# An edge loop of a graph network: how many steps ahead rows are gathered, records fetched and one-hots made

## The chip, the cores and the metric

The kernel runs on one core of a Trainium2 chip. Its time is that of one execution on the device in microseconds (us). Five engines work side by side and meet through semaphores: PE (TensorE, matmuls), DVE (VectorE), ACT (ScalarE), POOL (GpSimd, which here also issues the indirect transfers) and SP (SyncE, which issues direct transfers). Every engine runs its own instructions in the order in which they are written.

## What is computed

A layer norm, one message-passing layer over 1250 nodes and 40000 edges, then a layer norm and a mixture of 8 experts (top 2). The change lies in the edge part:

```python
pd0 = p0[edge_dst]
ip1 = jnp.einsum('eum,eum->eu', p1[edge_dst], p1[edge_src]) / 3.0
s0 = jnp.concatenate([pd0, pd0, ip1], axis=-1)
...
w = ssp(edge_attr @ W_f1) @ W_f2 * (ssp(s0 @ W_s1) @ W_s2)
w1, w2, w3, w4 = jnp.split(w, 4, axis=-1)
x0e, x1e = split_irreps(x[edge_src])
out0 = w1 * x0e * sh0[:, None] + w4 * (jnp.einsum('eum,em->eu', x1e, sh1) / jnp.sqrt(3.0))
out1 = w2[:, :, None] * x0e[:, :, None] * sh1[:, None, :] + w3[:, :, None] * x1e * sh0[:, None, None]
out = jax.ops.segment_sum(merge_irreps(out0, out1), edge_dst, num_segments=old_x.shape[0])
```

`ssp` is softplus less ln 2. In the kernel the node that receives an edge's message is named by the input `src`, the node that sends it by `dst`.

## The kernel before

Three stages follow one another: `prepare` (node products, and the edges sorted by groups of 125 receiving nodes), `edges` (the loop that the change touches, from about 208 to 1416 us), and `ffn` (routing and experts, to the end at 2029 us).

`edges` runs over 166 steps of 256 edges, each as two tiles of 128. Every engine has a function `body(s)` that holds its part of one turn, and within one turn the engines work on different steps. The offsets in the bodies set how far ahead each piece is. For body s, in the order in which each engine runs it:

- **POOL** (lines 615 to 664): the two products v of step s (`vectors`, L645, 128x384 each), two indirect transfers that fetch the rows of the sending nodes for step s+5 (`gather`, L636, 128 rows of 896 numbers each), two that fetch the edges' records for step s+9 (`records`, L625). Ahead of the first body it issues records of steps 0 to 8 and gathers of steps 0 to 4: 28 transfers.
- **ACT** (L771 to L850): `filters(s+1, 0)` (fs, L796 and L798, copies out of PSUM), `transposed(s+5)` (ohT and recT, L817 and L818), `rounded(s+2)` (zc, L789), `inner(s+3)` (ipT, L811), `filters(s+1, 1)`, `terms(s+1, 0)` (L805), `softplus(s+3)` (soft, L779 to L784), `terms(s+1, 1)`, and last `onehots(s+7)` (off, L826, and oh, L830).
- **PE** (L852 to L945): `sums(s-1, 1)` (L916, L917), `filters(s+1, 0)` (L904, L907), `transposes(s+5)` (one-hots and records, L860, L861), `receivers(s+4)` (L870), `inner(s+3)` (L878, L879), `filters(s+1, 1)`, `hidden(s+3)` (L890 to L895), `sums(s, 0)`.
- **DVE** (L666 to L769): `split(s+1)` (z, L701), `weights(s)` (w, L681, two tiles), `products(s+3)` (prod, L688, the first reader of the gathered rows), `total(s-1)` (acc, L696), `halves(s+3)` (pair, L732), `softplus(s+2)` (ssp, L707), then `dot1`, `scalars`, `dot2`, `outputs` and `fourth` of step s.

Rows have 6 buffers (V), records and one-hots 10 (R), the transposed ones 5 (U). A producer waits until the step that last used its buffer is done: `gather` for `u_ready` and `term_ready`, `records` for `out1_done` and `oh_ready`. `transposes` waits for the one-hot of its own step:

```python
pe.wait_ge(rec_landed[s % U], 32 * (s // U + 1))
pe.wait_ge(S["oh_ready"], s + 1)
wait(pe, S["recT_ready"], s)
```

ACT's `filters` waits for PE's (`f_ps`), ACT's `softplus` for PE's `hidden` (`hid_done`).

Of the kernel before, what the change touches and what calls it, by code (L numbers as in the profile page):

```python
# [55 lines left out]
def wait(eng, sem, value):  # L56

    if isinstance(value, int) and value <= 0:
        return
    eng.wait_ge(sem, value)  # L60
# [476 lines left out]
def edges(nc, a, keep, scratch):  # L537
# [4 lines left out]
    with ExitStack() as ctx:  # L542
# [48 lines left out]
        def exists(s):  # L591
            return 0 <= s < STEPS

        def iterations(body):
            for s in range(-9, STEPS + 1):
                body(s)

        def group_of(eng, s):
            return eng.value_load(keep["step_group"][0:1, s:s + 1], min_val=0, max_val=G - 1)

        @block.sync
        def _(sp):
            def tables(s):
                k = s % U
                g = group_of(sp, s)
                wait(sp, S["hid_done"], s - U + 1)
                sp.dma_start(q0s[k][:, :, :].unsqueeze(1).bitcast(F32),
                             keep["tab"][:, bass.ds(g, 1), :, 3 * MUL:4 * MUL].bitcast(F32)).then_inc(q0_landed[k], 16)

            def body(s):  # L610
                if exists(s + 5):
                    tables(s + 5)
            iterations(body)

        @block.gpsimd
        def _(pool):
            for k in range(R):
                pool.memset(rec[k][:, :, REC:2 * HID], 0.0).then_inc(S["pad_set"], 1)
            pool.wait_ge(S["pad_set"], R)

            def records(s):
                wait(pool, S["out1_done"], 2 * (s - R + 1))
                wait(pool, S["oh_ready"], s - R + 1)
                for t in range(2):
                    pool.indirect_dma_start(  # L625
                        out=rec[s % R][:, t, 0:REC], out_offset=None, in_=a["rec"],
                        in_offset=bass.IndirectOffsetOnAxis(ap=keep["ids"][:, 2 * s + t:2 * s + t + 1], axis=0)
                    ).then_inc(rec_landed[s % U], 16)

            def gather(s):  # L630
                k = s % V
                pool.wait_ge(rec_landed[s % U], 32 * (s // U + 1))
                wait(pool, S["u_ready"], s - V + 1)
                wait(pool, S["term_ready"], 6 * (s - V + 1))
                for t in range(2):
                    pool.indirect_dma_start(  # L636
                        out=rows[k][:, t, :], out_offset=None, in_=scratch["rows"],
                        in_offset=bass.IndirectOffsetOnAxis(ap=rec[s % R][:, t, B_ID:B_ID + 1].bitcast(I32), axis=0)
                    ).then_inc(rows_landed[k], 16)

            def vectors(s, t):
                k = s % V
                pool.wait_ge(S["w_ready"], 2 * s + t + 1)
                wait(pool, S["out1_done"], 2 * s + t - 1)
                pool.tensor_tensor(v3[:, t, :, :], rows[k][:, t, 4 * MUL:ROW].rearrange("p (m u) -> p m u", m=3),  # L645
                                   w[:, t, MUL:2 * MUL].unsqueeze(1).to_broadcast([128, 3, MUL]),
                                   ALU.mult).then_inc(S["v3_ready"], 1)

            def body(s):
                vectors(s, 0)  # L650
                vectors(s, 1)
                if exists(s + 5):
                    gather(s + 5)
                if exists(s + 9):
                    records(s + 9)
            for s in range(2):
                records(s)
            for s in range(5):
                gather(s)
                records(s + 2)  # L660
            for s in range(7, 9):
                records(s)
            for s in range(STEPS):
                body(s)

# [105 lines left out]
        @block.scalar  # L771
        def _(act):
            act.preload_act_table_set("natural_log_exp_and_others")
            act.wait_ge(S["rows_set"], 8)

            def softplus(s):
                act.wait_ge(S["hid_done"], s + 1)
                wait(act, S["ssp_ready"], s)
                act.activation(soft[:, :], ps_hi[:, 0:2, :].rearrange("p a b -> p (a b)"), ACT.Abs  # L779
                               ).then_inc(S["abs_ready"], 1)  # L780
                act.wait_ge(S["abs_ready"], s + 1)
                act.activation(soft[:, :], soft[:, :], ACT.Exp, scale=-1.0).then_inc(S["exp_ready"], 1)
                act.wait_ge(S["exp_ready"], s + 1)
                act.activation(soft[:, :], soft[:, :], ACT.Ln, bias=keep["half"][:, :], scale=0.5).then_inc(S["ln_ready"], 1)  # L784

            def rounded(s):
                act.wait_ge(S["ssp_ready"], s + 1)
                wait(act, S["z_ready"], s)
                act.activation(zc[:, :], ssp[:, :], ACT.Copy, scale=sign[:, :]).then_inc(S["zc_ready"], 1)  # L789

            def filters(s, t):
                c = s % R
                n = 2 * s + t
                wait(act, S["w_ready"], n - 1)
                act.wait_ge(S["f_ps"], n + 1)
                act.activation(fs[:, t, 0:2 * MUL], ps_f[:, 0:2 * MUL], ACT.Copy,  # L796
                               scale=rec[c][:, t, SH:SH + 1]).then_inc(S["fs_ready"], 1)
                act.activation(fs[:, t, 2 * MUL:4 * MUL], ps_f[:, 2 * MUL:4 * MUL], ACT.Copy).then_inc(S["fs_ready"], 1)  # L798

            def terms(s, t):  # L800
                k, c = s % V, s % R
                act.wait_ge(rows_landed[k], 32 * (s // V + 1))
                wait(act, S["dot2_ready"], s - 1)
                for m in range(3):
                    act.activation(term[s % 2][:, m, t, :], rows[k][:, t, (4 + m) * MUL:(5 + m) * MUL], ACT.Copy,  # L805
                                   scale=rec[c][:, t, SH + 1 + m:SH + 2 + m]).then_inc(S["term_ready"], 1)

            def inner(s):
                act.wait_ge(S["ip_ps"], s + 1)
                wait(act, S["hid_done"], s)  # L810
                act.activation(ipT[:, :, :], ps_hi[:, 2:4, :], ACT.Copy, scale=1.0 / 3.0).then_inc(S["ip_ready"], 1)  # L811

            def transposed(s):
                k = s % U
                act.wait_ge(S["tr_done"], s + 1)
                wait(act, S["hid_done"], s - U + 1)
                act.activation(ohT[k][:, :, :], ps_tr[0:NG, 1:3, :], ACT.Copy).then_inc(S["ohT_ready"], 1)  # L817
                act.activation(recT[k][:, :], ps_tr[0:3 * HID, 0, :], ACT.Copy).then_inc(S["recT_ready"], 1)  # L818

            def onehots(s):  # L820
                c = s % R
                act.wait_ge(rec_landed[s % U], 32 * (s // U + 1))
                wait(act, S["oh_ready"], s)
                g = group_of(act, s)
                for t in range(2):
                    act.activation(off[:, t:t + 1, :], keep["iota"][:, bass.ds(g, 1), :], ACT.Square, scale=-1.0,  # L826
                                   bias=rec[c][:, t, A_ID:A_ID + 1]).then_inc(S["off_ready"], 1)
                act.wait_ge(S["off_ready"], 2 * s + 2)
                wait(act, S["tile_summed"], 2 * (s - R + 1))
                act.activation(oh[c][:, :, :], off[:, :, :], ACT.Relu, scale=-1.0, bias=1.0).then_inc(S["oh_ready"], 1)  # L830

            def body(s):
                if exists(s + 1):
                    filters(s + 1, 0)
                if exists(s + 5):
                    transposed(s + 5)
                if exists(s + 2):
                    rounded(s + 2)
                if exists(s + 3):
                    inner(s + 3)  # L840
                if exists(s + 1):
                    filters(s + 1, 1)
                    terms(s + 1, 0)
                if exists(s + 3):
                    softplus(s + 3)
                if exists(s + 1):
                    terms(s + 1, 1)
                if exists(s + 7):
                    onehots(s + 7)
            iterations(body)  # L850

        @block.tensor  # L852
# [837 lines left out]
```

## Time and profile before

| | |
|---|---|
| median of 3 runs | 2033.65 us (2032.16 to 2038.35) |
| the profiled execution | 2030.58 us, its span 2028.9 us |
| PE busy | 1887.0 us, 93% of the span |
| DVE busy | 1622.4 us, 80% |
| ACT busy | 1496.9 us, 74% |
| POOL busy | 1085.4 us, 53% |
| first w to last w of the edge loop | 242.7 to 1415.5 us |

A step in what follows is the time from one w on DVE to the next. Starts are counted from the start of the span. A matmul's end is modelled, so a busy PE is not PE at its peak; a figure in brackets behind a row is the idle time of the engine just before it and what ended it.

### The profile page before, as it was taken

The page shows a single profiled execution, that of the slowest core. Times are in us where ns is not written, and L with a number is a line of the kernel's source. Part 1 is how long each engine was busy: PE and PEld are TensorE (multiplying, and loading weights), DVE is VectorE, ACT ScalarE, POOL GpSimd, SP SyncE. Part 2 cuts the span into 40 slices and gives each one's busy share as a digit, 9 for nine tenths or more (in the row PEclk, how much of TensorE's full clock was granted, in tenths as well). Part 3 has the DMA queues.
Part 4 walks back from the last instruction along what each step waited for, and adds up shares of the span by engine and source line. Part 5 has one row for each costly group of instructions (what it writes and reads, how often), then busy time and mean ns, then how long its engine had stood idle before and what let it go on. Part 6 is the DMA issues. An engine that isn't in the chain of part 4 may idle for free. (4 is left out here: it accounts for less than half of the span.)

```text
span 2028.9 us, 40922 instructions
## 1 busy us (share of the span) xinstructions
PE 1887.0 (93%) x11147; PEld 1410.8 (70%) x11147; DVE 1622.4 (80%) x3904; ACT 1496.9 (74%) x4160; POOL 1085.4 (53%) x1094
## 2 busy tenths in 40 slices
PE   1777599999999999999999999998869999999997
PEld 1466366666666666666666666665669888988896
DVE  8966399999999999999999999999446444644462
ACT  2987599999999999999999999997435444544452
POOL 0000788888888888888888888884001111111110
PEclk9988799999999999999999999999979999999999
DMA  2011444555444444454444555551266777777773
GB/s 77 14 32 40 145 152 152 155 156 157 154 153 153 151 154 157 154 157 153 154 151 151 158 155 156 154 153 56 89 222 209 247 234 241 233 235 237 253 225 94
DMA packets 116412, 318.17 MB, mean 157 GB/s; under 512 B 17462, under 2 KB 66931, under 8 KB 116189
## 3 DMA queue, kind: packets, MB, share of 16 engines
q0 software_dynamic: 43232, 172.97, 28.3%
q1 hardware_dynamic: 70155, 141.42, 21.0%
q8 instruction: 96, 1.57, 0.3%
q10 hardware_dynamic: 2802, 1.17, 0.3%
q14 instruction: 127, 1.04, 0.2%
HBM read 277.04 MB, written 17.20 MB: 145 GB/s over the span
## 5 line engine op out<-in xcount | busy, mean ns | idle before, releaser
L625 POOL DMA_INDIRECT rec<-in_rec,ids x332 | 345.9, 1042 | 101.2 <-DVE feat L745 94.5
L636 POOL DMA_INDIRECT rows<-node_rows,rec x332 | 323.5, 974 | 78.0 <-issue 77.6
L645 POOL TENSOR_TENSOR v<-rows,w 128x384 f32<-128x384 f32 x332 | 328.5, 1017 | 31.8 <-DVE w L681 28.9
L916 PE MATMUL ps_sum<-feat,oh 128*125 128x512 f32 x664 | 340.4, 594 | 2.9 <-DVE w L737 2.9
L805 ACT ACTIVATE term<-rows,rec 128x128 f32<-128x128 f32 x996 | 323.6, 392 | 0.0
L745 DVE SCALAR_TENSOR_TENSOR feat<-feat,rec,v 128x128 f32<-128x128 f32 x996 | 287.2, 339 | 0.1
L1576 PE MATMUL ps_h<-xT,w 128*128 128x256 f32 x1920 | 250.0, 286 | 1.3 <-DVE w L1513 1.3
L1477 ACT ACTIVATE gate<-ps_h,raw 128x256 f32<-128x256 f32 (+1 forms) x136 | 58.5, 431 | 260.6 <-PE ps_h L1576 149.9
L1576 PEld LDWEIGHTS ps_h<-xT,w 128*128 128x128 f32 x1920 | 239.1, 190 | 14.7 <-issue 10.2
L904 PE MATMUL ps_f<-w,z 64*128 64x512 f32 x664 | 242.2, 444 | 2.0 <-issue 1.9
L907 PE MATMUL ps_s<-w,z 64*128 64x512 f32 x664 | 242.3, 444 | 0.0
L917 PEld LDWEIGHTS ps_sum<-w,oh 128*125 128x125 f32 x664 | 124.9, 188 | 161.0 <-issue 161.0
L1425 POOL DMA_INDIRECT out_x<-y,token x27 | 48.5, 1795 | 329.6 <-ACT y L1468 290.1
L681 DVE TENSOR_TENSOR w<-ps_s,fs 128x512 f32<-128x512 f32 x332 | 211.6, 675 | 0.0
L796 ACT ACTIVATE fs<-ps_f,rec 128x256 f32<-128x256 f32 x332 | 154.8, 466 | 60.3 <-PE ps_f L904 60.3
L688 DVE TENSOR_TENSOR prod<-ps_a,rows 128x768 f32<-128x768 f32 x166 | 156.2, 941 | 18.9 <-DMA rows<-node_rows,rec 12.1
L870 PE MATMUL ps_a<-tab,ohT 125*128 x664 | 159.8, 363 | 0.0
L878 PE MATMUL ps_hi<-ident,pair 128*128 128x128 f32 x664 | 140.5, 293 | 3.3 <-DVE ssp L707 3.1
L878 PEld LDWEIGHTS ps_hi<-ident,pair 128*128 128x128 f32 x664 | 100.5, 191 | 43.6 <-issue 39.9
L879 PE MATMUL ps_hi<-ident,prod 128*128 128x128 f32 x664 | 128.9, 276 | 0.0
L904 PEld LDWEIGHTS ps_f<-w,z 64*128 64x128 f32 x664 | 97.9, 185 | 43.4 <-issue 4.0
L1598 PE MATMUL ps_y<-w,act_a 128*128 128x512 f32 x480 | 127.4, 401 | 0.0
(282 smaller groups left out, 4368.6 us busy)
## 6 DMA issues: line engine op xcount, KB each, us to landing
raw<-in_wc SPq DMA_DIRECT2D x136, 769.0 KB, 5.5
q0s<-tab SPq DMA_DIRECT2D x166, 125.0 KB
rec<-in_rec,ids POOLq DMA_INDIRECT x332, 3.5
rows<-node_rows,rec POOLq DMA_INDIRECT x332, 4.4
x<-in_x SPq DMA_DIRECT2D x1, 2500.0 KB
node_rows<-acc SPq DMA_DIRECT2D x10, 250.0 KB
out_x<-x SPq DMA_DIRECT2D x10, 224.0 KB
x_rows<-acc SPq DMA_DIRECT2D x10, 224.0 KB
```

The costliest lines, as they stand in the source:

```text
L625: pool.indirect_dma_start(out=rec[s % R][:, t, 0:REC], out_offset=None, in_=a["rec"], in_offset=bass.IndirectOffsetOnAxis(ap=keep["ids"][: ...
L636: pool.indirect_dma_start(out=rows[k][:, t, :], out_offset=None, in_=scratch["rows"], in_offset=bass.IndirectOffsetOnAxis(ap=rec[s % R][:, ...
L645: pool.tensor_tensor(v3[:, t, :, :], rows[k][:, t, 4 * MUL:ROW].rearrange("p (m u) -> p m u", m=3), w[:, t, MUL:2 * MUL].unsqueeze(1).to_b ...
L681: dve.tensor_tensor(w[:, t, :], ps_s[:, t, :], fs[:, t, :], ALU.mult).then_inc(S["w_ready"], 1)
L745: ins = dve.scalar_tensor_tensor(feat[:, t, (1 + m) * MUL:(2 + m) * MUL], feat[:, t, 4 * MUL:5 * MUL], rec[c][:, t, SH + 1 + m:SH + 2 + m] ...
L805: act.activation(term[s % 2][:, m, t, :], rows[k][:, t, (4 + m) * MUL:(5 + m) * MUL], ACT.Copy, scale=rec[c][:, t, SH + 1 + m:SH + 2 + m]) ...
L870: ins = pe.matmul(ps_a[:, t, 0:3 * MUL].unsqueeze(1).unsqueeze(1), ohT[k][:, t, :], keep["tab"][:, bass.ds(g, 1), h:h + 1, 0:3 * MUL], sta ...
L878: pe.matmul(ps_hi[:, 2 + t, :], pair[:, t, :], keep["ident"][:, :], start=True, stop=False)
L904: f = pe.matmul(ps_f[:, :], z[0:64, t, :], keep["w2"][0:64, h, :], start=(h == 0), stop=(h == 1))
L907: ins = pe.matmul(ps_s[:, t, :], z[64:128, t, :], keep["w2"][64:128, h, :], start=(h == 0), stop=(h == 1))
L916: pe.matmul(ps_sum[:, :], oh[c][:, t, :], feat[:, t, 0:4 * MUL], start=(t == 0), stop=False)
L1576: ins = pe.matmul(ps_h[f % 4][:, h, :], w1[f % 4][:, i, at], xT[LARGES[s] % U][:, x, c, :], start=(c == 0 and i == x), stop=(c == 3 and i ...
```

## The change

Three distances get shorter: rows are gathered four steps ahead instead of five, records fetched seven ahead instead of nine, one-hots made six ahead instead of seven. Ahead of the loop POOL issues records of steps 0 to 6 and gathers of steps 0 to 3, 22 transfers. Nothing else differs; each instruction is still there once per step, and the buffers keep their number.

```diff
             def body(s):
                 vectors(s, 0)
                 vectors(s, 1)
-                if exists(s + 5):
-                    gather(s + 5)
-                if exists(s + 9):
-                    records(s + 9)
+                if exists(s + 4):
+                    gather(s + 4)
+                if exists(s + 7):
+                    records(s + 7)
             for s in range(2):
                 records(s)
-            for s in range(5):
+            for s in range(4):
                 gather(s)
                 records(s + 2)
-            for s in range(7, 9):
-                records(s)
+            records(6)
             for s in range(STEPS):
                 body(s)
...
                 if exists(s + 1):
                     terms(s + 1, 1)
-                if exists(s + 7):
-                    onehots(s + 7)
+                if exists(s + 6):
+                    onehots(s + 6)
             iterations(body)
```

On ACT, where body 2 ends and body 3 begins: `off` and `oh9` are the one-hots of step 9, `ohT3` the transposed one-hots of step 8 (buffer 3 of 5). Before:

```order
L826 ACTIVATE off<-iota,rec9 128x125 x2
L830 ACTIVATE oh9<-off 128x250 [waits off_ready]
L796 ACTIVATE fs<-ps_f,rec4 128x256 [waits f_ps,w_ready]
L798 ACTIVATE fs<-ps_f 128x256
L817 ACTIVATE ohT3<-ps_tr 125x256 [waits hid_done,tr_done]
```

and in the changed kernel, whose lines here are numbered one lower:

```order
L825 ACTIVATE off<-iota,rec8 128x125 x2
L829 ACTIVATE oh8<-off 128x250 [waits off_ready]
L795 ACTIVATE fs<-ps_f,rec4 128x256 [waits f_ps,w_ready]
L797 ACTIVATE fs<-ps_f 128x256
L816 ACTIVATE ohT3<-ps_tr 125x256 [waits hid_done,tr_done]
```

The one-hots of step 8 now stand directly ahead of the copies of body 3, and no longer a whole body ahead. PE's order is the same in both kernels; in its body 3 the transposes of step 8 wait for these one-hots, and the rest of the body stands behind them:

```order
L860 MATMUL ps_tr<-ident,oh8 125x128 [waits recT_ready,oh_ready,rec_landed3]
L860 MATMUL ps_tr<-ident,oh8 125x128
L861 MATMUL ps_tr<-ident,rec8 96x128
L870 ISA [waits prod_ready,ohT_ready]
L870 MATMUL ps_a<-tab,ohT2 128x384
L870 ISA
L870 MATMUL ps_a<-tab,ohT2 128x384 x3
L878 MATMUL ps_hi<-ident,pair 128x128 [waits ssp_ready,pair_ready]
L879 MATMUL ps_hi<-ident,prod 128x128
L878 MATMUL ps_hi<-ident,pair 128x128
L879 MATMUL ps_hi<-ident,prod 128x128
L904 MATMUL ps_f<-w2,z 128x512 [waits w_ready,fs_ready,z_ready]
```

On POOL, from the last transfers ahead of the loop into its first two bodies: `v3` is v (the 3 is part of its name), `rows0` to `rows5` and `rec0` to `rec9` are the buffers. Before:

```order
L636 DMA rows4<-node_rows,rec4 128x896 [waits rec_landed4]
L636 DMA rows4<-node_rows,rec4 128x896
L625 DMA rec6<-in_rec,ids 128x38 x2
L625 DMA rec7<-in_rec,ids 128x38 x2
L625 DMA rec8<-in_rec,ids 128x38 x2
L645 TENSOR_TENSOR v3<-rows0,w 128x384 [waits w_ready] x2
L636 DMA rows5<-node_rows,rec5 128x896 [waits rec_landed0]
L636 DMA rows5<-node_rows,rec5 128x896
L625 DMA rec9<-in_rec,ids 128x38 x2
L645 TENSOR_TENSOR v3<-rows1,w 128x384 [waits out1_done,w_ready] x2
```

and in the changed kernel:

```order
L625 DMA rec5<-in_rec,ids 128x38 x2
L625 DMA rec6<-in_rec,ids 128x38 x2
L645 TENSOR_TENSOR v3<-rows0,w 128x384 [waits w_ready] x2
L636 DMA rows4<-node_rows,rec4 128x896 [waits rec_landed4]
L636 DMA rows4<-node_rows,rec4 128x896
L625 DMA rec7<-in_rec,ids 128x38 x2
L645 TENSOR_TENSOR v3<-rows1,w 128x384 [waits out1_done,w_ready] x2
```

The gather of step 4 moved from ahead of the loop to behind the v of step 0, and the records of step 7 to behind that gather. The rows that are gathered behind the v of a step are read by DVE's products in the next body, where it was the one after that.

## Rows read from the trace of the kernel before

**Rows 1.** Busy by stretch: us, PE, PEld, DVE, ACT, POOL, PEclk, DMA, GB/s

```profile
400.00:600.00 200.00, 199.71 (x1096) 136.62 (x1096) 199.90 (x478) 183.58 (x562) 169.32 (x169) 1.00 0.50 155
...
1400.00:1410.00 10.00, 7.74 (x31) 4.49 (x30) 8.66 (x23) 7.32 (x22) 3.05 (x4) 0.83 0.00 0
1410.00:1420.00 10.00, 7.52 (x32) 4.37 (x30) 8.24 (x22) 3.24 (x10) 2.85 (x3) 1.00 0.00 1
```

**Rows 2.** Timeline of mid-loop, ACT: start us, us, engine, line, operation, [idle before]

```profile
903.40 0.47 ACT L796 ACTIVATE fs<-ps_f,rec 128x256 f32<-128x256 f32 x1 [0.34 <-PE ps_f L904]
...
907.77 0.41 ACT L830 ACTIVATE oh<-off 128x250 f32<-128x250 f32 x1
```

**Rows 3.** Timeline of the same step, PE: start us, us, engine, line, operation

```profile
907.36 0.48 PE L860 MATMUL ps_tr<-ident,oh 128*125 128x128 f32 x2
...
907.71 0.96 PE L870 MATMUL ps_a<-tab,ohT 125*128 x4
...
908.61 0.46 PE L878 MATMUL ps_hi<-ident,pair 128*128 128x128 f32 x2
...
909.67 0.50 PE L904 MATMUL ps_f<-w,z 64*128 64x512 f32 x1
```

**Rows 4.** Timeline of the same step, DVE and POOL: columns as in rows 2

```profile
904.88 1.27 DVE L681 TENSOR_TENSOR w<-ps_s,fs 128x512 f32<-128x512 f32 x2
...
905.86 1.98 POOL L645 TENSOR_TENSOR v<-rows,w 128x384 f32<-128x384 f32 x2
...
906.08 0.94 DVE L688 TENSOR_TENSOR prod<-ps_a,rows 128x768 f32<-128x768 f32 x1
...
907.54 0.59 DVE L732 TENSOR_TENSOR pair<-prod 128x256 f32<-128x256 f32 x1
...
908.05 0.41 DVE L707 SCALAR_TENSOR_TENSOR ssp<-ps_hi,soft 128x256 f32<-128x256 f32 x1
...
909.30 0.94 POOL L636 DMA_INDIRECT rows<-node_rows,rec  x1 [0.30 <-issue]
...
911.99 1.27 DVE L681 TENSOR_TENSOR w<-ps_s,fs 128x512 f32<-128x512 f32 x2
```

**Rows 5.** Timeline of the loop's start, ACT and PE, where PE waits

```profile
215.08 0.41 ACT L830 ACTIVATE oh<-off 128x250 f32<-128x250 f32 x1
...
215.63 0.76 PE L860 MATMUL ps_tr<-ident,oh 128*125 128x128 f32 x2 [12.61 <-ACT oh L830]
```

**Rows 6.** Timeline of PE in the loop's start, low clock and full clock

```profile
224.88 0.76 PE L860 MATMUL ps_tr<-ident,oh 128*125 128x128 f32 x2 [4.55 <-ACT recT L818]
...
228.20 0.63 PE L879 MATMUL ps_hi<-ident,prod 128*128 128x128 f32 x2
...
239.48 0.94 PE L870 MATMUL ps_a<-tab,ohT 125*128 x4
240.26 0.39 PE L878 MATMUL ps_hi<-ident,pair 128*128 128x128 f32 x2
```

**Rows 7.** Timeline of the loop's end, DVE and POOL

```profile
1373.91 1.28 DVE L681 TENSOR_TENSOR w<-ps_s,fs 128x512 f32<-128x512 f32 x2
...
1376.58 0.41 DVE L732 TENSOR_TENSOR pair<-prod 128x256 f32<-128x256 f32 x1
...
1387.78 1.27 DVE L681 TENSOR_TENSOR w<-ps_s,fs 128x512 f32<-128x512 f32 x2
...
1374.68 1.98 POOL L645 TENSOR_TENSOR v<-rows,w 128x384 f32<-128x384 f32 x2 [2.16 <-DVE w L681]
```

**Rows 8.** The instructions of line 636, the gather of rows

```profile
DMA to landing us min/median/max: 3.5/4.4/6.6
```

**Rows 9.** Timeline of PE, ACT and DVE up to the first w

```profile
239.04 0.57 PE L860 MATMUL ps_tr<-ident,oh 128*125 128x128 f32 x2
...
240.27 0.41 ACT L830 ACTIVATE oh<-off 128x250 f32<-128x250 f32 x1
...
242.71 1.28 DVE L681 TENSOR_TENSOR w<-ps_s,fs 128x512 f32<-128x512 f32 x2
```

## The prediction

> **What bounds the kernel now.** I read the busy shares by stretch first. Between 400 and 600 us PE and DVE are busy for all of the 200 us, ACT for 184 and POOL for 169, at the full clock [rows 1]. So the edge loop, which runs from 242.71 to the end of the last step at about 1416 us, has two engines with no idle time and two with a little. The timeline of one step then shows who leads. A step lasts 911.99 - 904.88 = 7.11 us from one w product on DVE to the next [rows 4]. DVE goes from instruction to instruction, but its `pair` addition takes 0.59 us there, and 0.41 us near the end of the loop, where POOL issues no record transfers and waits 2.16 us for DVE [rows 4, 7]. There the step is (1387.78 - 1373.91) / 2 = 6.93 us [rows 7]. In mid-loop POOL goes from its last record transfer straight into v, and v ends (905.86 + 1.98 = 907.84) just inside `pair`. So POOL's issue work sets 7.11 us, DVE follows 0.18 us behind its own pace, and PE and ACT fit in.
>
> The edit changes no count of instructions. It changes how many steps lie between a producer and its consumer. There are four such pairs, and each has to be read as a distance in time.
>
> **Records to gather and to one-hots.** Records of step s+7 are issued in POOL's body s, the gather of s+4 in the same body, so a gather reads records issued three bodies earlier instead of four, more than two whole steps (14 us) before it. ACT's one-hot of s+6 reads records issued at the end of POOL's body s-1, with a step of 7.11 us and more between them. The longest landing that the rows show for the larger gather is 6.6 us [rows 8]. Both stay hidden. The waits for free buffers (`out1_done`, `oh_ready`, `u_ready`, `term_ready`) look one or two steps further back than before, and cost nothing.
>
> **Rows to products.** The second gather of a step starts at 909.30, and DVE's products would read its rows in the next body at 906.08 + 7.11 = 913.19, which is 3.89 us later; before, it was 11.0 us. Landing took 3.5 to 6.6 us, 4.4 in the median [rows 8]. This cover is gone. It is a loop over two bodies: v to second gather 909.30 - 905.86 = 3.44, landing 4.4, products to the next w 911.99 - 906.08 = 5.91, less the 0.18 of `pair` 5.73, w to v 0.77 (1373.91 to 1374.68): 14.34 us, or 7.17 a step [rows 4, 7, 8]. With the longest landing in every step it is 8.27, with the shortest 6.7. Alone it would cost about 0.06 x 161 = 10 us. It is hidden if another loop is longer than that, and one is.
>
> **One-hots to transposes.** This is the step that decides. ACT makes a one-hot as the last thing of its body; PE transposes the one-hot of s+5 in its body s, behind the first filters. Before, that one-hot came from ACT's body s-2. In the rows, the one-hot that ends at 907.77 + 0.41 = 908.18 [rows 2] is used by PE's transposes one step after those at 907.36 [rows 3], with 7.11 - 0.82 = 6.29 us to spare. Now the one-hot comes from ACT's body s-1, so the very one-hot that ends at 908.18 is wanted at 907.36: 0.82 us too late. Behind the waiting transposes PE has everything else queued: the receivers' matmuls, the inner products, the second filters. ACT waits for those filters with its next `fs` (it does so now: 0.34 us, PE L904 [rows 2]), and its next one-hot stands behind that `fs`, the terms and the softplus. So it is no shift that is paid once. It closes a loop over one step:
> - one-hot's end to the start of the transposes where PE stood waiting: 215.63 - (215.08 + 0.41) = 0.14 [rows 5];
> - transposes to second filters: 909.67 - 907.36 = 2.31 [rows 3], less what the inner products waited for DVE's ssp (908.05 + 0.41 = 908.46 [rows 4]): receivers to inner products take 908.61 - 907.71 = 0.90 here and 240.26 - 239.48 = 0.78 where ssp was long done [rows 3, 6], so 2.19;
> - second filters to the start of `fs`, which waits for their end: 903.40 + 7.11 - 909.67 = 0.84 [rows 2, 3];
> - `fs` to the one-hot's end on ACT, back to back: 908.18 - 903.40 = 4.78 [rows 2].
>
> The sum is 7.95 us. The bounds: 7.85 if the start after the semaphore and the hand-over to ACT overlap better than here, 8.1 if PE's stream restarts as slowly as the 0.1 to 0.2 us of "issue" gaps, or the ssp wait stays. I take 7.95.
>
> What else would be late at 7.95? DVE's own work is 6.93 and POOL's 7.11, so both get idle time, 1.0 and 0.8 us; the rows loop needs 7.17. PE's sums run before the transposes, right behind the hidden layer, and keep their place relative to the filters; DVE's addition into acc waits for them and takes up DVE's idle time. The rows' landing may be up to 5.9 us (14.34 - 4.4 = 9.94; 15.9 - 9.94) before it lengthens anything.
>
> **The sum.** From the first w (242.71 [rows 9]) to the one of step 161 (1387.78 [rows 7]) there are 161 steps: 1145.1 us. The last transposes are those of step 165, in body 160, so these 161 run at 7.95: 1280.0 us, 134.9 more. The steps behind stay as they are. The front: POOL issues 22 transfers before its first v instead of 28, at 1.25 us each (7.5 us less), but the first w hangs on ACT and PE. The one-hot of step 5 ended at 240.68, 1.6 us after PE began the transposes of step 4 at 239.04 [rows 9]; now step 4's is the one in that place, so these transposes, and the w behind them, come at least 1.8 us later, and the same happened one body earlier. I take +3, with -5 (POOL and earlier records count in full) and +5 as bounds. Together +138 against the profiled execution's 2030.58: 2168.5; that execution lay 3.1 below the median of 2033.65, so **2171 us**.
>
> **The clock.** The row shows 1.00 (2.4 GHz) for the loop, with PE never idle [rows 1]. Now PE idles about 0.85 us in each 7.95. Where it was busy for 7.74 of 10 us the granted clock fell to 0.83 in part, where it was busy for 7.52 of 10 it stayed at 1.00 [rows 1]. A loop that is 89% busy lies above both, so I leave the clock at 1.00.
>
> The Trainium skill, TensorE: Matmul & The Clock Gate (HAM oscillation), tells of loops in which a wait in every turn sends the clock down again and again. By that rule the new wait could be such a one, and the trace agrees in so far as its falls stand where PE had waits. What such a fall would do here is the first rival.
>
> **Rivals.**
> 1. *The clock falls in the new gaps.* At the low clock transposes to the end of the inner products took 228.20 + 0.63 - 224.88 = 3.95 us, against 2.31 [rows 3, 6]: 1.64 more in the loop that now decides. In one step of three it costs 0.33 x 1.64 x 161 = 87 us: 2258. For it: PE's idle time was zero. Against: the 1.00 at 7.52 of 10. 8%.
> 2. *The rows' landing decides and the one-hot's loop is mostly slack.* 7.17 to 7.5 a step: 2047 to 2100, say 2060. For it: 3.89 us of cover against a median of 4.4. Against: the loop of 7.95 is longer and each of its parts has a row. 5%.
> 3. *Faster.* If PE's transposes really had room (if they could start 0.96 us later with what stands behind them still on time), the loop would stay with POOL at 7.11, and the six transfers less in front of it would bring everything forward by up to 7.5 us, less 0.4 for two more steps with record transfers: 2027. It decides from the point at which 0.14 + 2.19 + 0.84 + 4.78 comes under 7.11, and it is 0.84 over. 3%.
> 4. *The code does not do what it says.* The order of ACT's instructions shows each one-hot directly ahead of the body whose transposes use it, so I give this 1%, with no change as result.
>
> **Chances.** The forecast's mechanism has 83%. Its spread: 0.1 us either way in the loop is -16 or +24 us, the front -8 or +2, the base 3. The range 2148 to 2208 covers it, and holds about 8 in 10 with part of rival 1. About 0.3% (6 us) is what a measurement can tell from no change. Faster by more 3%, within it 3%, slower by more 94%.
>
> **What the changed profile would show.** w to w 7.95 us for 161 steps; PE's transposes waiting for ACT's oh, 0.8 to 1.2 us in each of some 160 steps; ACT's wait for the filters still about 0.34; DVE idle about 1 us a step (ahead of acc or products), POOL about 0.8 ahead of v, and `pair` back at 0.41; PE's busy share of the span down to about 87% with the same busy time; a clock of 1.00 in the loop; the experts' stage as before. It would be wrong if the step were nearer to 7.2 (rival 2) or 7.11 with no wait on oh, or if the clock's row showed falls inside the loop.

## The result and the profile after

| | before | after |
|---|---|---|
| median | 2032.91 us (2030.68 to 2038.35, 4 runs) | 2156.49 us (2150.96 to 2157.73, 4 runs) |
| ratio | | 1.0605, 95% interval 1.0587 to 1.0623 |
| profiled execution, span | 2028.9 us | 2155.0 us |
| first w on DVE | 242.71 | 248.60 |
| w of step 161 | 1387.78 | 1509.82 |
| a step between, mean (median) | 7.11 us (7.11) | 7.83 us (7.80) |

The kernel became 124 us, or 6.05%, slower; 2171 was forecast, with 2148 to 2208 as range. The spans split it up: the first w comes 5.9 us later, the 161 steps behind it take 1261.2 instead of 1145.1 us (116.1 more), and what follows takes 4.1 us more. The loop is nearly all of it. Executions that ran in a slower state of the chip are left out of every time and ratio below.

The page of the changed kernel, busy times by engine:

```profile
PE 1876.3 (87%) x11147; PEld 1427.5 (66%) x11147; DVE 1611.8 (75%) x3904; ACT 1516.9 (70%) x4160; POOL 1082.3 (50%) x1094
```

The counts of instructions are those of before and the busy times are within 1.5% of them. Only the shares fell, PE's from 93% to 87%: no engine works more, all of them wait. The busy times by stretch, with the columns of [rows 1]:

```profile
250.00:260.00 10.00, 7.25 (x31) 5.93 (x32) 6.63 (x16) 6.56 (x20) 5.98 (x7) 0.66 0.36 109
260.00:270.00 10.00, 9.40 (x50) 6.26 (x51) 8.13 (x19) 8.68 (x27) 7.90 (x8) 1.00 0.36 111
...
400.00:600.00 200.00, 178.02 (x995) 125.45 (x994) 180.02 (x433) 170.87 (x515) 153.51 (x155) 1.00 0.47 139
```

PE and DVE now stand still for a tenth of the loop, and the granted clock stays at 1.00 there. In the first step it does not (0.66 from 250 to 260 us); more of that below.

One step in mid-loop, all engines (line numbers are one lower than before; this answers to [rows 2 to 4]):

```profile
900.64 1.29 DVE L680 TENSOR_TENSOR w<-ps_s,fs 128x512 f32<-128x512 f32 x2
...
904.40 0.41 ACT L829 ACTIVATE oh<-off 128x250 f32<-128x250 f32 x1
...
904.91 0.46 PE L859 MATMUL ps_tr<-ident,oh 128*125 128x128 f32 x2 [0.85 <-issue]
...
905.23 0.95 PE L869 MATMUL ps_a<-tab,ohT 125*128 x4
...
906.02 0.38 PE L877 MATMUL ps_hi<-ident,pair 128*128 128x128 f32 x2
...
907.00 0.49 PE L903 MATMUL ps_f<-w,z 64*128 64x512 f32 x1
...
907.83 0.47 ACT L795 ACTIVATE fs<-ps_f,rec 128x256 f32<-128x256 f32 x1 [0.33 <-PE ps_f L903]
...
908.42 1.27 DVE L680 TENSOR_TENSOR w<-ps_s,fs 128x512 f32<-128x512 f32 x2
...
909.18 1.96 POOL L645 TENSOR_TENSOR v<-rows,w 128x384 f32<-128x384 f32 x2 [0.78 <-DVE w L680]
...
909.62 0.94 DVE L687 TENSOR_TENSOR prod<-ps_a,rows 128x768 f32<-128x768 f32 x1
...
911.35 0.69 DVE L695 TENSOR_TENSOR acc<-ps_sum,acc 125x512 f32 x1 [0.79 <-PE ps_sum L916]
...
911.96 0.41 DVE L731 TENSOR_TENSOR pair<-prod 128x256 f32<-128x256 f32 x1
912.20 0.41 ACT L829 ACTIVATE oh<-off 128x250 f32<-128x250 f32 x1
```

The one-hot ends at 904.81, and the transposes start at 904.91. Walk round the loop: 0.10 to the transposes, 907.00 - 904.91 = 2.09 to the second filters, 907.83 - 907.00 = 0.83 to `fs`, and 912.61 - 907.83 = 4.78 to the end of the next one-hot: 7.80 us, the step's median. DVE waits ahead of acc for PE's sums (0.79), POOL ahead of v for w (0.78), and `pair` is back at 0.41. The whole loop as waits, 400 to 1300 us:

```profile
PEld ps_tr L859 <- issue: 144.7, 115, 1.5
...
PE ps_tr L859 <- issue: 98.0, 115, 1.1
POOL v L645 <- DVE w L680: 87.1, 111, 1.0
ACT ipT L810 <- PE ps_hi L878: 76.2, 115, 0.7
DVE acc L695 <- PE ps_sum L916: 69.8, 104, 1.2
```

This view calls PE's wait "issue", not "ACT oh". The semaphore is tested by PE's sequencer in an instruction of its own, and the matmul's record shows only that it came late. That it is the one-hot is read from the times: the first weight load of the transposes starts 0.07 us behind the one-hot's end, in the median over the steps, where it was 6.29 before.

### The profile page after: what moved, and what is told of

Its sections match the earlier page's. It is cut to its first block and busy times, and to the rows that moved or that the text cites. A ratio compares the mean times of both kernels' runs of the same rounds, so it can differ in the third digit from the quotient of the medians.

```text
span 2155.0 us, 40922 instructions
## 1 busy us (share of the span) xinstructions
PE 1876.3 (87%) x11147; PEld 1427.5 (66%) x11147; DVE 1611.8 (75%) x3904; ACT 1516.9 (70%) x4160; POOL 1082.3 (50%) x1094
## 5 line engine op out<-in xcount | busy, mean ns | idle before, releaser
L859 PE MATMUL ps_tr<-ident,oh 128*125 128x128 f32 x332 | 77.0, 314 | 162.1 <-issue 147.0
L859 PEld LDWEIGHTS ps_tr<-ident,oh 128*125 128x125 f32 x332 | 49.6, 189 | 229.6 <-issue 229.6
L687 DVE TENSOR_TENSOR prod<-ps_a,rows 128x768 f32<-128x768 f32 x166 | 157.8, 951 | 48.9 <-DMA rows<-node_rows,rec 41.1
L695 DVE TENSOR_TENSOR acc<-ps_sum,acc 125x512 f32 x166 | 114.7, 691 | 103.7 <-PE ps_sum L916 102.2
L810 ACT ACTIVATE ipT<-ps_hi 128x256 f32<-128x256 f32 x166 | 63.9, 385 | 115.6 <-PE ps_hi L878 115.6
L877 PE MATMUL ps_hi<-ident,pair 128*128 128x128 f32 x664 | 130.1, 277 | 2.0 <-DVE ssp L706 1.9
```

What stands on the lines that cost most here:

```text
L687: dve.tensor_tensor(prod[:, :, :], ps_a[:, :, 0:3 * MUL], rows[k][:, :, 0:3 * MUL], ALU.mult).then_inc(S["prod_ready"], 1)
```

## Experiments

All ratios are against the kernel before on the same chip, with 95% intervals; its median was 2029.13 us beside experiments 1 to 4, 2034.94 beside 5, 7, 8 and 10, and 2038.92 beside 6 and 9.

**1. The one-hots alone: seven to six ahead, rows at five, records at nine.**

```diff
-                if exists(s + 7):
-                    onehots(s + 7)
+                if exists(s + 6):
+                    onehots(s + 6)
```

> Only the one-hots move, from seven steps ahead to six; rows stay at five, records at nine. Theory A (the loop of ACT's one-hot and PE's transposes sets the step): 7.80 us from w to w as in the changed kernel, whose 28 instead of 22 transfers ahead of the loop change little; 2145 to 2158 us. Rival B (the rows' landing sets it): rows are five ahead, so 7.11 us a step and 2033 us.

Measured: 2156.96 us (2152.74 to 2161.64), ratio 1.0632 (1.0613 to 1.0652), 7.79 us a step in the median, transposes 0.07 us behind the one-hot. This one edit makes the whole loss. DVE's wait for rows is gone in this run, and the time is still that of the changed kernel.

**2. The rows alone: five to four ahead, records at nine, one-hots at seven.**

```diff
-                if exists(s + 5):
-                    gather(s + 5)
+                if exists(s + 4):
+                    gather(s + 4)
...
-            for s in range(5):
+            for s in range(4):
                 gather(s)
                 records(s + 2)
-            for s in range(7, 9):
+            for s in range(6, 9):
                 records(s)
```

> Only the rows' gather moves, from five steps ahead to four; records stay at nine, one-hots at seven. Theory A: no loss of the size of the change; what is left is the loop over two bodies through the landing, 7.17 us a step by the median of one landing (2042 us), 7.34 if the later of the two landings is 4.75 us (2070 us). Rival B: most of the loss, over 2130 us.

Measured: 2105.95 us (2102.93 to 2107.91), ratio 1.0376 (1.0359 to 1.0394), 7.47 us a step in the median and 7.54 in the mean. So this edit too would have cost 77 us by itself, more than the 2042 to 2070 that I had expected, though it is not what costs in the changed kernel. Two views of this run; first who waited, 400 to 1300 us, then DVE and POOL in the timeline:

```profile
ACT ipT L811 <- PE ps_hi L879: 62.1, 104, 0.8
PEld ps_hi L878 <- DVE pair L732: 53.7, 97, 0.9
DVE prod L688 <- DMA rows<-node_rows,rec: 50.2, 86, 1.7
```

```profile
906.15 1.28 DVE L681 TENSOR_TENSOR w<-ps_s,fs 128x512 f32<-128x512 f32 x2
907.43 0.96 DVE L688 TENSOR_TENSOR prod<-ps_a,rows 128x768 f32<-128x768 f32 x1
908.69 0.69 DVE L696 TENSOR_TENSOR acc<-ps_sum,acc 125x512 f32 x1 [0.30 <-issue]
...
913.59 1.28 DVE L681 TENSOR_TENSOR w<-ps_s,fs 128x512 f32<-128x512 f32 x2
...
906.92 1.97 POOL L645 TENSOR_TENSOR v<-rows,w 128x384 f32<-128x384 f32 x2 [0.79 <-DVE w L681]
909.03 0.97 POOL L636 DMA_INDIRECT rows<-node_rows,rec  x1
910.31 0.95 POOL L636 DMA_INDIRECT rows<-node_rows,rec  x1 [0.30 <-issue]
```

The loop over two bodies, in medians over mid-loop: v to second gather 3.40 (3.39 in the rows above), from there to the landing of the last rows of both gathers 4.90 (the trace gives both landings for only a third of the steps), products to the next w 5.78, w to v 0.77. That is 14.85, or 7.43 a step, against the 7.47 measured. Of the forecast's 14.34 one term was too small: the landing, where the later of two gathers counts (4.90) and not any one of them (4.4). The mean step is longer than the median, as some products wait up to 1.7 us for rows. The step shown is itself one of the longer ones: products to w take 913.59 - 907.43 = 6.16, with 0.30 us of "issue" ahead of acc; the trace does not say what that is.

**3. The changed kernel with one-hots back at seven** (and records at eight, which these need).

```diff
-                if exists(s + 7):
-                    records(s + 7)
+                if exists(s + 8):
+                    records(s + 8)
...
-            records(6)
+            for s in range(6, 8):
+                records(s)
...
-                if exists(s + 6):
-                    onehots(s + 6)
+                if exists(s + 7):
+                    onehots(s + 7)
```

> The changed kernel with its one-hots back at seven steps ahead (and records at eight, since one-hots at seven need them), rows at four. Theory A: the loss goes but for the rows' part, as in the run with the gather alone: 2035 to 2070 us. Rival B: as slow as the changed kernel, 2156 us.

Measured: 2109.28 us (2105.26 to 2113.18), ratio 1.0392 (1.0368 to 1.0415), the same as the rows alone within the intervals. The one-hots' share goes, the rows' comes out. Neither theory had a price as high as this for it; with experiment 2 it is the rows' loop. The records' distance, eight here and nine there, shows nothing. Records at seven were not tried alone, but experiment 1, with nine, has the whole loss already.

**4. The changed kernel, one-hots ahead of the second terms in ACT's body.**

```diff
+                if exists(s + 6):
+                    onehots(s + 6)
                 if exists(s + 1):
                     terms(s + 1, 1)
-                if exists(s + 6):
-                    onehots(s + 6)
```

> The changed kernel, with the one-hots of step s+6 ahead of the second three term products in ACT's body instead of behind them. Theory A: three term products (0.88 us from the first start to that of the next instruction) leave the loop, 7.80 - 0.88 = 6.92, under the 7.1 of DVE and POOL; the distance of six costs nothing any more and only the rows' loop is left: 2035 to 2075 us. Rival C (a one-hot one step later costs by itself, wherever it stands in ACT's body): 2140 us or more.

Measured: 2122.60 us in the median of three executions (2116.16 to 2125.44), ratio 1.0446 (1.0413 to 1.0479), 7.47 us a step in the median. A fourth execution took 7908.24 us and is left out; nothing on record says why. Faster than the changed kernel, slower than expected, and between the two theories' figures. The step is that of the rows' loop, so this run cannot tell what the one-hot's loop has come to. The next one can. It is 17 us above experiment 2, and its transposes still stand 0.07 us behind the one-hot; how the two loops share that was not followed up.

**5. One-hots alone at six, and ahead of the second terms** (the edit of 1 with the move of 4).

> Only the one-hots move: to six steps ahead, and ahead of the second three term products in ACT's body. Rows at five, records at nine. Theory A: 7.80 less the 0.88 us of the terms is 6.92, under the 7.11 of the kernel before, and no loop through the landing is left: 2028 to 2042 us. Rival C (a distance of six costs wherever the one-hots stand): over 2100 us.

Measured: 2059.18 us (2058.69 to 2064.04), ratio 1.0127 (1.0094 to 1.0160), 7.22 us a step. Of the 0.68 us that six cost, 0.57 are back. The rest is again the loop, since the transposes still stand 0.07 us behind the one-hot:

```profile
901.33 0.47 ACT L796 ACTIVATE fs<-ps_f,rec 128x256 f32<-128x256 f32 x1 [0.33 <-PE ps_f L904]
...
904.39 0.69 ACT L826 ACTIVATE off<-iota,rec 128x125 f32 x2 [0.18 <-issue]
...
905.11 0.41 ACT L830 ACTIVATE oh<-off 128x250 f32<-128x250 f32 x1
...
905.62 0.46 PE L860 MATMUL ps_tr<-ident,oh 128*125 128x128 f32 x2 [0.25 <-issue]
```

ACT's part is 905.52 - 901.33 = 4.19, not 4.78 - 0.88 = 3.90: a one-hot that follows the softplus directly starts later, 0.69 us behind the start of the last softplus instruction (903.70) where the terms had started 0.41 behind it, and 0.18 of that is idle time ("issue"). 0.10 + 2.09 + 0.83 + 4.19 = 7.21. I had counted the loop at 6.92 and free; it is 0.1 over the 7.11 of the kernel before.

**6. One-hots alone at six, and ahead of softplus and second terms.**

```diff
                     terms(s + 1, 0)
+                if exists(s + 6):
+                    onehots(s + 6)
                 if exists(s + 3):
                     softplus(s + 3)
                 if exists(s + 1):
                     terms(s + 1, 1)
-                if exists(s + 7):
-                    onehots(s + 7)
```

> Only the one-hots move: six steps ahead, and ahead of ACT's softplus and second terms. Theory A: only fs, three terms and the one-hot are left of ACT's part (some 2.8 of 4.78 us), so the loop is near 5.9 us, well under 7.11, and the distance of six is free but for the loop's start: 2030 to 2042 us, with time to spare between one-hot and transposes. Rival C (six costs wherever they stand): over 2055 us, as with the smaller move (2059).

Measured: 2037.85 us (2032.41 to 2039.58), ratio 0.9985 (0.9956 to 1.0014): no loss. 7.11 us a step, transposes 1.33 us behind the one-hot. One-hots six steps ahead are free once ACT's other work is out of the loop. Rival C is out.

**7 and 8. One activation more ahead of each one-hot, in the changed kernel and in the one before.** It writes a tile that nobody reads.

```diff
+        spare_off = sb("spare_off", [128, 1, NG])
...
+                act.activation(spare_off[:, :, :], keep["iota"][:, bass.ds(g, 1), :], ACT.Square, scale=-1.0,
+                               bias=rec[c][:, 0, A_ID:A_ID + 1]).then_inc(S["off_ready"], 1)
-                act.wait_ge(S["off_ready"], 2 * s + 2)
+                act.wait_ge(S["off_ready"], 3 * s + 3)
```

> The changed kernel with one activation of 128x125 more ahead of each one-hot (it writes a tile that nobody reads). Theory A: ACT's part of the loop grows by one such instruction, 0.29 us from start to start, in each of 161 steps: 47 us more than the changed kernel, about 2203 us, 8.09 a step. Rival B (landing decides): no more than 10 us above the changed kernel.

> The kernel before with the same activation more. Theory A: the one-hot has 6.29 us to spare and ACT 0.34 us of idle time a step, so 0.29 more costs nothing: 2030 to 2040 us. If ACT's own work were what counts, 47 us more as in the changed kernel: 2077 us.

Measured: 2201.84 us in the changed kernel (2200.34 to 2203.17), ratio 1.0820 (1.0786 to 1.0853), 45 us more than without it, 8.08 us a step instead of 7.80. In the kernel before 2032.98 us, ratio 1.0000 (0.9983 to 1.0017). The same 0.29 us of ACT's work cost its full length in the one and nothing in the other: the sign of a loop that sets the step, and of one that has room.

**9. Rows alone at four ahead, issued ahead of the two v of POOL's body** (the edit of 2, with the order of POOL's body turned).

```diff
             def body(s):
+                if exists(s + 4):
+                    gather(s + 4)
                 vectors(s, 0)
                 vectors(s, 1)
-                if exists(s + 4):
-                    gather(s + 4)
```

> Rows four steps ahead as in the run with the gather alone (2106 us), but POOL issues the gather ahead of the two v of its body instead of behind them. If that run's loss is the loop v, gather, landing, products, w, v over two bodies, then the v (2.1 us) and the wait for w leave it and nothing late is left: 7.11 us a step, 2028 to 2045 us. If rows only four steps ahead cost by themselves (a buffer, the DMA queue), it stays above 2090 us.

Measured: 2035.23 us in the median of eight executions (2033.21 to 2043.39), ratio 0.9978 (0.9941 to 1.0016), 7.10 us a step; the rows now land 2.8 us before the products begin, in the median, though the landing of the later gather took longer (5.48 us against 4.90). Four steps ahead is enough when the gather does not stand behind v.

**10. The kernel before, with DVE's ssp ahead of its pair addition.** The prediction had said that POOL's issue work sets 7.11 us and that `pair` is held up by v; this tests both.

```diff
-                if exists(s + 3):
-                    halves(s + 3)
                 if exists(s + 2):
                     softplus(s + 2)
+                if exists(s + 3):
+                    halves(s + 3)
```

> The kernel before with DVE's ssp ahead of its pair addition, so that pair starts after POOL's v has ended. If DVE and POOL hold each other (pair waits for v, and POOL's next transfers for DVE), the step goes from 7.11 to about 6.95: 2005 to 2012 us. If POOL's issue work alone sets 7.11 us, as the prediction said, pair gets shorter and DVE waits elsewhere: 2030 us, no change.

Measured: 2020.59 us (2016.95 to 2026.54, 7 runs), ratio 0.9926 (0.9903 to 0.9949): faster than both kernels. 7.02 us a step, between the two expectations:

```profile
905.10 1.07 POOL L625 DMA_INDIRECT rec<-in_rec,ids  x1 [0.30 <-DVE feat L745]
906.47 0.95 POOL L625 DMA_INDIRECT rec<-in_rec,ids  x1 [0.31 <-issue]
907.44 1.98 POOL L645 TENSOR_TENSOR v<-rows,w 128x384 f32<-128x384 f32 x2
```

POOL still has no idle time ahead of v, but its first record transfer takes 1.07 us where it took 1.15 in the kernel before (1.06 and 1.15 in the median), which is the 0.09 us of the step. DVE has no idle time either, and its `pair` takes 0.52 instead of 0.59, so the rows do not say that one of the two alone sets the step. They hold each other: only DVE's order was changed, and POOL's issue got shorter.

## Why the prediction was right, and where it was off

**The deciding step** held. One-hot to transposes was named as the loop that decides, and experiments 1, 6, 7 and 8 show it: alone it makes the loss, out of ACT's way it makes none, and it grows one for one with ACT's work. The direction, the place and the waits came as forecast (transposes on the one-hot 0.85 us, DVE ahead of acc, POOL ahead of v, `pair` at 0.41, PE's share at 87%, `fs` still waiting 0.33).

**The loop's terms.** Forecast 7.95, measured 7.80:

| term | forecast | measured |
|---|---|---|
| one-hot to transposes | 0.14 | 0.10 |
| transposes to second filters | 2.19 | 2.09 |
| second filters to fs | 0.84 | 0.83 |
| fs to one-hot's end | 4.78 | 4.78 |

The first came from a row at the loop's start, where the two transposes themselves took 0.76 us instead of 0.48 (the low clock). Of the second, the part without the ssp wait was right (0.79 from receivers to inner products, forecast 0.78), but inner products to filters shrank from 1.06 to 0.98 and transposes to receivers from 0.35 to 0.32. That fits a PE that waited with the next instructions ready, but no run took it apart. The lower bound of 7.85 was still above the truth; over 161 steps the 0.15 make 24 us. The mean step was longer than the median, 7.83, with the long first steps and some rows that land late; the page's row for the products (busy, mean ns, idle before, what ended most of it):

```profile
L687 DVE TENSOR_TENSOR prod<-ps_a,rows 128x768 f32<-128x768 f32 x166 | 157.8, 951 | 48.9 <-DMA rows<-node_rows,rec 41.1
```

Part of these 41.1 us lies in DVE's idle time anyway. In all the loop cost 116.1 us where the sum had 134.9. That is the term that was mis-sized. It looks smaller in the total, 2171 against 2156, because the front and the end came out 2.9 and 4.1 us dearer than forecast; that part of the closeness is luck.

**The front** cost 5.9 us, outside the bounds of -5 to +5. The mechanism was right (the one-hots moved behind ACT's softplus), but it was counted for two bodies at about 1.8 us and taken as +3. In the changed kernel the transposes of every step from the second on begin 0.10 us behind their one-hot's end; those of step 3 start at 235.97 and those of step 4 at 244.26, where they had started at 231.52 and 239.04, so 4.5 and 5.2 us later. Part of this was run at a lower clock: the granted clock was 0.55 from 230 to 240 us and 0.83 from 240 to 250, where it had been 0.83 and 1.00. How much of the 5.9 us that makes was not taken apart.

A further fall came just behind the first w, in the first of the 161 steps. PE in the changed kernel there:

```profile
250.17 0.39 PE L903 MATMUL ps_f<-w,z 64*128 64x512 f32 x1
...
253.31 0.76 PE L859 MATMUL ps_tr<-ident,oh 128*125 128x128 f32 x2 [2.75 <-issue]
...
253.94 1.63 PE L869 MATMUL ps_a<-tab,ohT 125*128 x4
```

After 2.75 us of waiting for the one-hot the receivers' matmuls take 1.63 us for the same four that took 0.95. The first step lasts 10.37 us (258.97 - 248.60), against 7.65 before, and that is in the 116.1. So rival 1 did occur in the loop's first bodies, where PE waited 2.2 to 2.8 us at a time; in mid-loop, with 0.85 us of idle time in 7.80, it did not. The Trainium skill's section on HAM oscillation (TensorE: Matmul & The Clock Gate) tells of a matmul loop whose clock falls again in every turn, where the wait for a transfer is longer than the work between two waits. This trace shows no such fall between 260 and 1500 us.

**The end** was forecast at no cost and took 4.1 us, 3.4 of them in the last four steps (30.5 instead of 27.1 us). The sum stopped one step early: the transposes of step 165, in body 160, hold up the w of step 162 and not only that of 161, and the step between these two w lasts 7.80 us instead of 6.90, and 7.78 in experiment 1. That is 0.9 of the 3.4. Experiment 1, with rows at five, has no more than this (28.0 us for the four steps). In the changed kernel the next products also waited 0.66 us for rows, and the granted clock was 0.83 from 1520 to 1530 us; what each of these costs was not taken apart.

**Rival 2** was ranked rightly below the one-hots and priced wrongly: 2047 to 2100 for the case that it decides, against 2105.95 when it was made to decide. Its failing term is the landing, taken as the median of any one gather where the later of two counts. In the changed kernel the rows' loop is nearly hidden, and the two edits do not add up: 128 us and 77 us alone (experiments 1 and 2), 124 together. The step is set by the longest loop, not by the sum.

**What bounds the kernel before** was half right. POOL is full, but its 7.11 us are no property of POOL alone: experiment 10 brought them to 7.02 by DVE's order.

## What to carry to other kernels

A look-ahead distance is not a safety margin in steps: each one closes a loop through producer, semaphore, consumer, and what stands in order behind both. Add up that loop from rows and compare it with the step; below it the distance is free, above it every step pays the difference, and only the longest loop counts. If a shorter distance is wanted, moving the producer to the front of its engine's body gives the room back (experiments 6 and 9).

## What was not expected of the hardware

- A wait tested by PE's sequencer costs little more than itself: the transposes' first weight load started 0.07 us behind the one-hot's end, in the median.
- Small idle times appear where there were none: in the step shown of experiment 2 0.30 us of "issue" ahead of acc on DVE (over 0.1 us in 33 of 130 steps in mid-loop, 1 in the kernel before), and 0.18 ahead of the one-hot on ACT (experiment 5). What they are is not shown.
- POOL's issue of an indirect transfer takes 0.95 us in one place of its body and 1.15 in another (second and first record transfer, medians of the kernel before), and the 1.15 came down to 1.06 when only DVE's order changed; moving that one DVE addition by one place made the kernel 0.74% faster.
